# Draining two work banks with ScalarE and VectorE in turn in a cross-attention kernel

## What was changed

A drained work is now taken by two engines in turn. ScalarE copies the first bank to the target, and VectorE then adds the second bank to it (or, for wt, gl and the first two works, each engine copies its own part). Before, VectorE alone took both banks, in one reduction over them (wt and gl in two copies; the first two works were shared already). ScalarE's part stands behind its exponential of step u + 2; VectorE's part moves behind its sum of step u + 2 and waits for the new semaphore work_half. The last work, the sums of the denominators, is split alike.

```diff
--- before.py
+++ after.py
@@ -181,7 +181,7 @@
         zeros_ready = sem("zeros_ready")
         consts_ready = sem("consts_ready")
         work_done = sem("work_done")
-        first_copied = sem("first_copied")
+        work_half = sem("work_half")
         work_ready = sem("work_ready")
         scores_ready = sem("scores_ready")
         probs_ready = sem("probs_ready")
@@ -202,7 +202,6 @@
         inv_loaded = sem("inv_loaded")
         limits_done = sem("limits_done")
         left_zeroed = sem("left_zeroed")
-        v_left_ready = sem("v_left_ready")
         left_ready = sem("left_ready")
         left_loaded = sem("left_loaded")
         left_added = sem("left_added")
@@ -447,7 +446,7 @@
                     pe.wait_ge(probs_ready, u - 1)
                 if u == 0:
                     pe.wait_ge(work_ready, COUNT["q", 0, 0])
-                    pe.wait_ge(first_copied, COUNT["q", 0, 0])
+                    pe.wait_ge(work_half, COUNT["q", 0, 0])
                 if c == 0 and u > 0:
                     pe.wait_ge(work_ready, COUNT["q", pair, h])
                 if u == 1:
@@ -713,22 +712,54 @@
                 act.wait_ge(scores_ready, u + 1)
                 nc.scalar.activation(probs[:, u % RING, :], s_ps[:, u % 2, :], ACT.Exp, scale=SCALE).then_inc(probs_ready, 1)
 
-            def copy_first(found):
-
-                mine, target, _, _ = pieces_of(found)
+            def take_half(found):
+                target, n = target_of(found)
+                if found[0] == "d":
+
+                    act.wait_ge(norm_done, found[1])
                 act.wait_ge(work_done, COUNT[found])
-                nc.scalar.activation(target, mine, ACT.Copy).then_inc(first_copied, 1)
+                mine = banks_of(found)[0][:, 0:n]
+                if found in WHOLE:
+                    mine, target, _, _ = pieces_of(found)
+                nc.scalar.activation(target, mine, ACT.Copy).then_inc(work_half, 1)
+
+            def take_left(found):
+                kind = found[0]
+                act.wait_ge(work_done, COUNT[found])
+                if kind == "kl":
+                    nc.scalar.activation(k_left[:, :], w_ps[:, 0, 0:PAIRS * LEFT], ACT.Copy).then_inc(work_half, 1)
+                elif kind == "vl":
+                    nc.scalar.activation(v_left[:, :], w_ps[:, 0, 0:PAIRS * LEFT], ACT.Copy).then_inc(work_half, 1)
+                elif kind == "wt":
+                    nc.scalar.activation(wq_turned[:, :, part(0)], w_ps[:, 0, :].rearrange("p (n d) -> p n d", d=DH),
+                                         ACT.Copy).then_inc(work_half, 1)
+                elif kind == "gl":
+                    nc.scalar.activation(spread(g_left[:, :], 0),
+                                         w_ps[:, 0, 0:PAIRS * LEFT].rearrange("p (n k) -> p n k", k=LEFT),
+                                         ACT.Copy).then_inc(work_half, 1)
+                elif kind == "sl":
+                    nc.scalar.activation(p_left[:, :], w_ps[:, 0, :], ACT.Copy).then_inc(work_half, 1)
+                else:
+                    act.wait_ge(left_zeroed, 3)
+                    nc.scalar.activation(vw_left[part(0), 0, :], w_ps[part(0), 0, 0:D], ACT.Copy)
+                    nc.scalar.activation(vw_left[part(1), 1, :], w_ps[part(1), 0, 0:D], ACT.Copy).then_inc(work_half, 1)
 
             act.dma_start(wq_sb[:, 0:2 * DH], w_q[:, 0:2 * DH]).then_inc(first_w_loaded["q"], 16)
             act.dma_start(xT_sb[:, 0:QH], xT[:, 0:QH]).then_inc(x_loaded[0], 16)
-            for found in WHOLE:
-                copy_first(found)
+            for found in FIRST[:3]:
+                take_half(found)
             exps(0)
+            take_half(FIRST[3])
             exps(1)
             for u in range(UNITS):
                 t, c = place(u)
                 if u + AHEAD < UNITS:
                     exps(u + AHEAD)
+                found = work_at(t, c)
+                if found is not None and found[0] in LEFT_WORK.values():
+                    take_left(found)
+                elif found is not None:
+                    take_half(found)
                 if t == 0 and c == LEFT_EXP_STEP:
 
                     act.wait_ge(work_ready, COUNT["sl", 0, 0])
@@ -740,6 +771,7 @@
 
                         act.wait_ge(norm_done, t)
                     nc.scalar.activation(o_a[:, :], o_ps[:, 0, :], ACT.Copy).then_inc(o_a_ready, 1)
+            take_half(("d", PASSES - 1, 0))
 
             def general():
                 def head_of_tile(pair, t, head, n):
@@ -791,21 +823,17 @@
             nc.vector.memset(limits[:, :, :], 1.0).then_inc(limits_set, 1)
             dve.wait_ge(limits_set, 1)
 
-            def add_banks(target, banks):
-                return nc.vector.tensor_reduce(out=target, in_=banks.rearrange("p r n -> p n r"), axis=AX.X, op=ALU.add)
-
-            def take(found):
+            def add_half(found):
                 target, n = target_of(found)
-                if found[0] == "d":
-
-                    dve.wait_ge(norm_done, found[1])
-                dve.wait_ge(work_done, COUNT[found])
                 if found in WHOLE:
                     _, _, mine, target = pieces_of(found)
+                    dve.wait_ge(work_done, COUNT[found])
                     nc.vector.tensor_copy(target, mine).then_inc(work_ready, 1)
                     return
-                banks = o_ps if found == FIRST[3] else w_ps
-                add_banks(target, banks[:, :, 0:n]).then_inc(work_ready, 1)
+
+                dve.wait_ge(work_half, COUNT[found])
+                nc.vector.tensor_tensor(out=target, in0=target, in1=banks_of(found)[1][:, 0:n],
+                                        op=ALU.add).then_inc(work_ready, 1)
 
             def add_sums(u):
                 t, c = place(u)
@@ -828,34 +856,34 @@
                 nc.vector.tensor_tensor(out=sums[0:LEFT, t % 2, :], in0=sums[0:LEFT, t % 2, :], in1=left_rows[:, :],
                                         op=ALU.add).then_inc(left_added, 1)
 
-            def take_left(found):
+            def finish_left(found):
                 kind = found[0]
 
-                dve.wait_ge(work_done, COUNT[found])
+                dve.wait_ge(work_half, COUNT[found])
                 if kind == "kl":
-                    last = add_banks(k_left[:, :], w_ps[:, :, 0:PAIRS * LEFT])
+                    nc.vector.tensor_tensor(out=k_left[:, :], in0=k_left[:, :], in1=w_ps[:, 1, 0:PAIRS * LEFT],
+                                            op=ALU.add).then_inc(work_ready, 1)
                 elif kind == "vl":
-                    add_banks(v_left[:, :], w_ps[:, :, 0:PAIRS * LEFT]).then_inc(v_left_ready, 1)
-                    dve.wait_ge(v_left_ready, 1)
                     dve.wait_ge(left_zeroed, 3)
                     for head in range(2):
-                        last = nc.vector.tensor_copy(spread_wide(head),
-                                                     v_left[part(head), :].rearrange("p (n k) -> p n k", k=LEFT))
+                        last = nc.vector.tensor_tensor(
+                            out=spread_wide(head), in0=v_left[part(head), :].rearrange("p (n k) -> p n k", k=LEFT),
+                            in1=w_ps[part(head), 1, 0:PAIRS * LEFT].rearrange("p (n k) -> p n k", k=LEFT), op=ALU.add)
+                    last.then_inc(work_ready, 1)
                 elif kind == "wt":
-                    for n in range(2):
-                        last = nc.vector.tensor_copy(wq_turned[:, :, part(n)],
-                                                     w_ps[:, n, :].rearrange("p (n d) -> p n d", d=DH))
+                    nc.vector.tensor_copy(wq_turned[:, :, part(1)],
+                                          w_ps[:, 1, :].rearrange("p (n d) -> p n d", d=DH)).then_inc(work_ready, 1)
                 elif kind == "gl":
-                    for n in range(2):
-                        last = nc.vector.tensor_copy(spread(g_left[:, :], n),
-                                                     w_ps[:, n, 0:PAIRS * LEFT].rearrange("p (n k) -> p n k", k=LEFT))
+                    nc.vector.tensor_copy(spread(g_left[:, :], 1),
+                                          w_ps[:, 1, 0:PAIRS * LEFT].rearrange("p (n k) -> p n k", k=LEFT)).then_inc(work_ready, 1)
                 elif kind == "sl":
-                    last = add_banks(p_left[:, :], w_ps[:, :, :])
+                    nc.vector.tensor_tensor(out=p_left[:, :], in0=p_left[:, :], in1=w_ps[:, 1, :],
+                                            op=ALU.add).then_inc(work_ready, 1)
                 else:
-                    dve.wait_ge(left_zeroed, 3)
                     for h in range(NQH):
-                        last = add_banks(vw_left[part(h), h, :], w_ps[part(h), :, 0:D])
-                last.then_inc(work_ready, 1)
+                        last = nc.vector.tensor_tensor(out=vw_left[part(h), h, :], in0=vw_left[part(h), h, :],
+                                                       in1=w_ps[part(h), 1, 0:D], op=ALU.add)
```

(15 more changed lines are left out.)

## The computation

```python
Q = (input_Q @ W_Q).reshape(b, -1, N_HEADS, D_K).transpose(0, 2, 1, 3)
K = (input_K @ W_K).reshape(b, -1, N_HEADS, D_K).transpose(0, 2, 1, 3)
V = (input_V @ W_V).reshape(b, -1, N_HEADS, D_V).transpose(0, 2, 1, 3)
scores = jnp.einsum('bhqd,bhkd->bhqk', Q, K) / np.sqrt(D_K)
attn = jax.nn.softmax(scores, axis=-1)
context = jnp.einsum('bhqk,bhkd->bhqd', attn, V)
context = context.transpose(0, 2, 1, 3).reshape(b, -1, N_HEADS * D_V)
out = context @ W_O + input_Q
mu = jnp.mean(out, axis=-1, keepdims=True)
var = jnp.var(out, axis=-1, keepdims=True)
return (out - mu) / jnp.sqrt(var + 1e-05)
```

## Baseline

| | |
|---|---|
| median of 3 | 1601.47 us (1601.42 to 1601.5) |
| the profiled execution | 1601.5 us, span 1599.6 us |
| TensorE (PE) busy | 1591.5 us, 99% of the span |
| PE weight loads busy | 1074.2 us, 67% |
| VectorE (DVE) busy | 1313.4 us, 82% |
| ScalarE (ACT) busy | 835.8 us, 52% |
| GpSimd (POOL) busy | 65.2 us, 4% |
| mean granted TensorE clock | 0.999 |

### Its profile

One profiled execution on the slowest core, in us unless ns is written; L12 is line 12 of the kernel. 1 busy time (PEld: TensorE's weight loads), 2 busy tenths in 40 slices (PEclk: granted clock), 3 DMA queues, 4 the chain that ended last, 5 costly groups with the idle time before them and its releaser, 6 DMA issues.

```text
span 1599.6 us, 39462 instructions
## 1 busy us (share of the span) xinstructions
PE 1591.5 (99%) x17468; PEld 1074.2 (67%) x17468; DVE 1313.4 (82%) x1226; ACT 835.8 (52%) x827; POOL 65.2 (4%) x42
## 2 busy tenths in 40 slices
PE   9999999999999999999999999999999999999998
PEld 4576677766777667766677666776677766777435
DVE  7888788887888788887798878988788887888876
ACT  4445554555545555456544565445654455544652
POOL 0001000010000001000010000000000000000100
PEclk9999999999999999999999999999999999999999
DMA  5000000000000000000000000000000000000000
GB/s 162 3 2 9 1 2 9 2 10 1 10 2 1 10 1 10 2 1 9 1 10 2 2 9 2 10 2 2 9 1 10 2 9 2 1 10 2 9 2 15
DMA packets 12990, 14.26 MB, mean 9 GB/s; under 512 B 4768, under 2 KB 8608, under 8 KB 12816
## 3 DMA queue, kind: packets, MB, share of 16 engines
q1 hardware_dynamic: 12528, 11.36, 2.3%
q10 hardware_dynamic: 288, 0.33, 0.1%
HBM read 10.60 MB, written 0.59 MB: 7 GB/s over the span
## 4 chain that ended last, share of the span: by engine, by line
PE 99%; DVE 0%; ACT 0%; issue 0%; DVEq 0%
PE o_ps L476 44%; PE s_ps L459 42%; PE w_ps L541 6%; PE w_ps L524 5%; PE s_ps L618 0%; PE s_ps L598 0%; PE o_ps L618 0%; PE w_ps L556 0%; PE w_ps L618 0%; PE w_ps L589 0%; DVE sums L821 0%; PE o_ps L494 0%; DVE k_all L795 0%; ACT probs L714 0%; DVE y L956 0%; PE w_ps L565 0%
## 5 line engine op out<-in xcount | busy, mean ns | idle before, releaser
L714 ACT ACTIVATE probs<-s_ps 128x1024 f32<-128x1024 f32 x801 | 823.1, 1028 | 735.6 <-PE s_ps L459 735.6
L821 DVE TENSOR_TENSOR sums<-sums,probs 128x1024 f32<-128x1024 f32 x785 | 968.1, 1233 | 214.5 <-ACT probs L714 206.3
L476 PE MATMUL o_ps<-probs,v_all 64*64 64x512 f32 x6408 | 943.5, 589 | 0.0
L459 PE MATMUL s_ps<-q_sb,k_all 64*64 64x512 f32 x6408 | 943.5, 589 | 0.0
L459 PEld LDWEIGHTS s_ps<-q_sb,k_all 64*64 64x64 f32 x6408 | 447.9, 133 | 238.8 <-issue 38.8
L476 PEld LDWEIGHTS o_ps<-probs,v_all 64*64 64x64 f32 x6408 | 425.0, 133 | 205.3 <-issue 34.0
L524 PEld LDWEIGHTS w_ps<-wv_sb,ctx_all 64*64 64x64 f32 x3176 | 122.4, 132 | 30.6 <-issue 1.7
L795 DVE TENSOR_REDUCE k_all<-w_ps 128x512 f32<-128x1024 f32 (+2 forms) x104 | 122.8, 1181 | 15.3 <-PE w_ps L541 14.5
L795 DVE TENSOR_REDUCE v_all<-w_ps 128x512 f32<-128x1024 f32 (+2 forms) x103 | 121.8, 1182 | 15.6 <-PE w_ps L524 15.5
L524 PE MATMUL w_ps<-wv_sb,ctx_all 64*64 64x128 f32 x3176 | 120.1, 269 | 0.1
L541 PE MATMUL w_ps<-ctx_all,wk_sb 64*64 64x512 f32 (+2 forms) x832 | 119.4, 573 | 0.0
(11 more groups left out here) (89 smaller groups left out, 123.7 us busy)
## 6 DMA issues: line engine op xcount, KB each, us to landing
inv_sum<-inv_dram SPq DMA_DIRECT2D x30, 128.0 KB, 2.9
ctx_all<-in_ctxT SPq DMA_DIRECT2D x11, 256.0 KB, 6.0
quad_rows<-quad_sums SPq DMA_DIRECT2D x60, 4.0 KB, 1.8
x_sb<-in_x SPq DMA_DIRECT2D x1, 512.0 KB, 9.5
wo_sb<-in_wo SPq DMA_DIRECT2D x1, 512.0 KB, 11.4
out<-y SPq DMA_DIRECT2D x4, 128.0 KB, 1.9
left_rows<-p_left SPq DMA_DIRECT2D x30, 8.0 KB
inv_left<-inv_dram SPq DMA_DIRECT2D x30, 8.0 KB
```

What stands on the lines that cost most here:

```text
L459: last = nc.tensor.matmul(s_ps[part(half), u % 2, head * QH:(head + 1) * QH], k_all[part(head), c * P + half * DH:c * P + (half + 1) * DH] ...
L476: last = nc.tensor.matmul(o_ps[part(head), rows, :], v_all[part(rows), c, part(head)], probs[part(rows), u % RING, head * QH:(head + 1) * QH],
L714: nc.scalar.activation(probs[:, u % RING, :], s_ps[:, u % 2, :], ACT.Exp, scale=SCALE).then_inc(probs_ready, 1)
L821: nc.vector.tensor_tensor(out=sums[0:rows, t % 2, :], in0=sums[0:rows, t % 2, :], in1=probs[0:rows, u % RING, :], op=ALU.add).then_inc(sum ...
```

## Timing with the edit

The kernel now needs 0.74% more time.

The changed kernel takes 1613.24 us (median of 6, 1612.73 to 1613.81) against 1601.49 us for the kernel before (median of 6): +11.75 us, ratio 1.0074 (95% interval 1.006 to 1.0087). The time lies above the range that was given. The profiled execution has a span of 1611.8 us (1599.6 before).

A forecast was written before the change was run, and what follows sets the result against it. TensorE was taken to bound the kernel; late handoffs in pass 0's three runs of neighbouring works summed to 4.9 + 1.0 + 1.3 = +7.2 us. Forecast 1608 us, 8 times in 10 between 1604 and 1611.

The forecast's parts named there:

- TensorE bounds the kernel, and the shorter VectorE instructions give nothing back: Whole kernel: TensorE's groups follow every 0.86 us; VectorE's 1.23 us reduction was hidden, so nothing is gained there.
- In pass 0, where works stand in neighbouring steps, about every second handoff pays: Pass 0, steps 0 to 2, 6 to 8, 14 to 26: next works start late, 1.3, 1.0 and 4.9 us lost.
- 0.95 us was reckoned: Pass 0, neighbouring works: sum to 51.2, addition to 51.9, next work at about 52.1, 0.95 us late.
- The 0.8 us that were taken off for small gaps: Pass 0, third run of works: six of twelve handoffs cost 5.7 us, less 0.8 us of gaps already there.
- The strongest way to no loss: Pass 0: VectorE finishes its sum before TensorE's work is drained, handoffs stay covered, time stays 1601.8 us; within 0.2% 0.17.
- From pass 1 on the works lie at least two steps apart, so that the new handoff still fits: From pass 1 on: works over 3.4 us apart, so the new handoff fits; no loss was counted.
- the 3.4 us that I gave as the least distance: From pass 1 on: works at least two steps apart were said to lie over 3.4 us apart.
- At the end of the last pass the split drain is even: Last take: one reduction becomes a copy and an addition beginning at the same end of the o_a copy; about even.
- the 1601.8 us named for an unchanged time: Whole kernel: the time expected to stay if pass 0's handoffs were covered after all; within 0.2% had chance 0.17.

## Review

### Why the prediction missed: one more instruction in front of the drain

The kernel became slower, +11.75 us (1601.49 to 1613.24 us), and 1608 us with 1604 to 1611 had been predicted. The main cause of the outcome is the place of VectorE's part of the drain in VectorE's order (behind the running sum, and in step 40 of a pass also behind the rows of the left keys), not the split between two engines. With the split kept and only VectorE's order put back (drain first, then the running sum, then the left rows), the kernel took 1601.27 us, the kernel before beside it 1601.06 us. With the order alone changed and no split, it took 1627.37 us. Where the time went is told below by the starts of ScalarE's exponentials, one for each step, compared between the traces.

- "TensorE bounds the kernel, and the shorter VectorE instructions give nothing back": right. VectorE's busy time fell from 1313.4 to 1209.6 us, and with its order put back the kernel with the split was as fast as before, no faster, with 1201.4 us.
- "In pass 0, where works stand in neighbouring steps, about every second handoff pays": right in kind, too large in size. In the three stretches of neighbouring works (steps 0 to 2, 6 to 8 and 14 to 26) 6.2 us were lost (0.93, 0.74 and 4.51 us), not 7.2 us (1.3, 1.0 and 4.9 us). In the second and third a late handoff paid 0.72 to 0.86 us where 0.95 us was reckoned, mostly since the next work starts 0.05 us after the addition ends and not 0.2 us. The 0.8 us that were taken off for small gaps stand in no row. It alternates as predicted: a late work gives VectorE the time to do its sum before the next one is drained.
- "The strongest way to no loss is that VectorE gets through its sum before the work is there": this did not happen. In pass 0, step 18, the exponential ended at 58.54 and the sum began at 58.57, after ScalarE had already begun to copy its half of the work (58.44).
- "From pass 1 on the works lie at least two steps apart, so that the new handoff still fits": this is the step that failed. It held for all steps but one. In step 40 of passes 0 to 14 VectorE also adds the rows of the left keys, 1.21 us for only 4 partitions (the running sum over 128 partitions takes 1.22 us), and the change puts the drain behind that as well. The sum had nothing for this place, in pass 0 or later. From the start of a work, VectorE begins its sum after about 1.4 us; sum 1.22, left rows 1.21 and addition 0.69 us bring that to 4.5 us, and a work two steps on is due after 4.3 us (five groups of 0.86 us). Where the first work is half as wide, the addition takes 0.40 us, which makes 4.2 us, and the next work is due after 3.87 us. Without the left rows the first sum is 3.3 us, which fits even in the 3.4 us that I gave as the least distance. Each of the 15 passes lost between 0.32 and 0.50 us there, 6.0 us in all. With only the left rows moved behind the drain the kernel took 1606.83 us, so this one place is half of the loss, and the step that took the time out of the range.
- "At the end of the last pass the split drain is even": right. The reciprocal behind it starts 12.41 us later than before, exactly as late as the last exponential.
- Sum as predicted, 7.2 us (on top of the measured 1601.47 us that makes 1608.7 us, where 1608 was written; the 1601.8 us named for an unchanged time stands in no row either). As measured by the exponentials, 6.18 us in pass 0's crowded steps and 6.0 us at step 40, together 12.2 us, which is the whole difference of the two profiled spans (1599.6 and 1611.8 us). The medians differ by 11.75 us.

Why the new order can cost at all: VectorE runs what it is given in order. In step 40 of pass 2 ScalarE's half was in SBUF at 310.17 us, and VectorE's addition to it began at 312.39 us, behind a sum and the left rows that TensorE had no need of yet. The Trainium skill ("TensorE: Matmul & The Clock Gate", section "Architectural detail: the array is 16× 32×32, not 1× 128×128") calls the queues of ScalarE and VectorE strict FIFO; the trace agrees: the left rows began at 311.25 us, when the half had been ready for 1.08 us, and still went first.

ScalarE's part is shown to be all but harmless: with its 231 added instructions in place, the kernel with VectorE's order put back was as fast as the kernel before. In a crowded step the drain through both engines ended 0.21 us later after the work's start than the single reduction had, 0.13 us of it from ScalarE's exponential in front of the copy. The next work followed the drain by 0.06 us, so there is no more room in it: such a handoff lost 0.08 or 0.09 us, 0.6 us in seven of them. VectorE's busy time, 112.0 us lower in that kernel than before, is shown to be worth nothing here.

### What to carry to other kernels

When an instruction moves back in an engine's order, list everything that now stands in front of it in every kind of step, the rare ones too (an instruction of 1.21 us that ran 15 times cost 6 us here), and compare the sum with when the waiting engine comes back. Put what the bounding engine waits for first in the others' order, even where they have spare time: VectorE was idle for a quarter of the run, and its order still cost 12 us. A lower busy time off the chain is worth nothing, and a busy share of 99% before and after does not show a loss of 0.7%; a periodic instruction, compared start by start, does.

### What was not expected of the hardware

An addition over 4 partitions took VectorE as long as one over 128: 1.21 us for 4x1024 elements, 1.22 us for 128x1024.

The recorded busy time of TensorE's weight loads fell from 1074.2 us to 647.6 us, with the same 17468 loads and the same pace of 0.86 us a group. The weight loads in the timeline after, around the first step-40 loss in pass 0:

```profile
113.98 0.74 PEld L475 LDWEIGHTS o_ps<-probs,v_all 64*64 64x64 f32 x8
...
116.56 0.21 PEld L540 LDWEIGHTS w_ps<-ctx_all,wk_sb 64*64 64x64 f32 x8 [0.98 <-DVE v_all L835]
...
117.91 0.15 PEld L458 LDWEIGHTS s_ps<-q_sb,k_all 64*64 64x64 f32 x4 [0.28 <-issue]
```

Just before that place eight loads fill 0.74 us of each group; after the wait at 116.56 four take 0.15 us, and 0.28 us pass idle. The kernel with only the left rows moved behind the drain, which loses nothing after pass 0, spends most of its run in the first picture (1065.1 us), the one with the order alone in the second (645.0 us). But the second is no sign of a loss: the kernel before shows it too, in about the first 70 us and again in its last pass, from a wait for ScalarE's copy on:

```profile
1488.68 0.74 PEld L459 LDWEIGHTS s_ps<-q_sb,k_all 64*64 64x64 f32 x8
...
1490.30 0.21 PEld L476 LDWEIGHTS o_ps<-probs,v_all 64*64 64x64 f32 x8 [0.89 <-ACT o_a L742]
...
1490.79 0.16 PEld L459 LDWEIGHTS s_ps<-q_sb,k_all 64*64 64x64 f32 x4 [0.27 <-issue]
```

What makes either picture stay is open. The change between them costs nothing that the exponentials show. The Trainium skill ("Perfetto Trace Analysis", section "Identifying the Most-Contended Engine") takes the FLOP utilization and the busy share of weight loads, not the busy share of matmuls, as a measure of how near TensorE is to its limit. Here that share fell from 67% to 40% where the pace in the undisturbed steps stayed the same and the time rose by 0.7%, so the measured pace decides.
